# Two graph layers on one core: the index map written in the first node pass, weights loaded at the start, and three reorderings

## The chip, the cores and the metric

The kernel runs on one of the eight cores of a Trainium2 chip. Its engines are TensorE (PE; its weight loads are shown apart as PEld), VectorE (DVE), ScalarE (ACT), GpSimd (POOL) and SyncE (SP), which only issues DMAs here. Each engine works through its own list of instructions in order and waits on semaphores for the others. The metric is the device time in microseconds (us), less is better.

## The reference

For 100,000 nodes with 128 features and 25,000 edges sorted by their destination, two residual layers are computed:

```
h = relu(layernorm(x));  x = x + attention(h, edges)           # 4 heads, softmax over each node's edges and its loop
h = relu(layernorm(x));  x = x + gru(messages(h, edges), h)    # message = h[src] @ message_W[edge type] + b, summed by dst
```

The attention's loop edges give every node at least its own value `h @ W`, so only nodes that receive an edge need the softmax. In the second layer the GRU's input part is its bias for a node without incoming messages.

## The kernel before, in words

The kernel is written by hand as a sequence of stages. In a stage each engine has its own list, and a barrier ends the stage (`end_phase`). Within a stage a helper `walk(beats, (at, count, body), ...)` sets the order: in beat b it calls, in the order in which the stages are listed, every `body(n)` with `at(n) <= b`. `lag(k)` puts item n into beat n + k. So the order of the tuples in a `walk` is the order on that engine within a beat.

- **Opening, four blocks (lines 151 to 504).** The first loads source, destination and type of the edges into `rows_i` (SP, lines 157 to 160), and counts whether the destinations are unsorted; beside it POOL makes, eight times, 12,500 rows of 16 numbers, and ACT stores them to `home` in DRAM (lines 173 to 191). `home` maps a node to the row that holds its features. The second block only works on unsorted edges. The third computes `keep` and `end_row` (is the neighbouring edge of the same destination) and the index tiles `src_idx`, `dst_idx`, `end_idx`. The fourth loads all weights (SP, line 413), splits biases into bf16 parts, transposes weights, and makes the masks CUT, REACH, `tile_cut`.
- **First node pass (lines 507 to 741).** 196 chunks of 512 nodes: SP loads X (`load`, 16 buffers) and, 26 beats later, stores a record of 544 KB per chunk (`store`); DVE takes statistics and adds, ACT normalizes, PE transposes and multiplies by W. POOL meanwhile scatters new numbers into `home` for the nodes that receive edges (line 578, 196 DMAs) and gathers from it `src_home` (line 584, 196 DMAs).
- **Attention and the GRU of nodes without messages (lines 744 to 1241).** 196 beats of node chunks: ACT `norms`, PE `transposes` into P_T, ACT `relus` out of P_T, PE `gates` (R, N, Z), ACT `sigmoids` (R, then Z), DVE `reset_gate`, ACT `tanhs`, DVE `h_minus_n`, POOL `z_times`, DVE `mix`, PE `tr_out`, DVE `add_out`. Interleaved: 49 edge chunks (POOL gathers them; DVE `scale`, PE `scaled_cols`, DVE scan `accumulate` into ACC, PE `acc_rows`, DVE `add_edges`, `edge_stats`), and seven batches of softmax work, each a serial chain between PE, DVE and ACT.
- **Messages (lines 1244 to 1473).** 49 chunks of 512 edges: POOL gathers sources, DVE multiplies by eight type masks (line 1344), PE sums eight products (line 1445) and one for the bias (1447), DVE scans (`total`, line 1355), PE makes the gate products (`gate_mm`, lines 1456 to 1463), DVE and ACT the GRU, PE transposes out (`tr_out`, line 1470), DVE adds the residual (`add_rows`, line 1384), POOL scatters to `out` (line 1323).

P_O, the bank that `tr_out` of the messages writes, exists once, so it waits until `add_rows` of the chunk before has read it:

```python
def tr_out(c):
    pe.wait_ge(summed, c + 1)
    if c:
        pe.wait_ge(x_out, c)
```

P_T, the bank of attention's transposes, also exists once: `transposes(c)` waits for `relu` of c - 1.

## Time and profile before

| | us |
|---|---|
| runs shown, median (lowest to highest) | 2597.6 (2593.17 to 2600.01) |
| the profiled execution | 2595.85 |
| its span, first to last instruction | 2594.1 |
| opening, until the first node pass | 104.75 |
| first node pass | to 768.2 |
| attention | to 1805.6 |
| messages | to the end |

Over the whole span PE is busy 79%, DVE 73%, POOL 68% and ACT 63%. These shares are means over stages with different limits. The page's 40 slices show for PE 0 and 1 in the first two slices, 7 and 8 up to attention's end, and 9 in the messages; the granted clock (PEclk) is 6 to 9 tenths in the node pass and 9 after it.

### The profile page before, as it was taken

How to read it: one execution, taken by the hardware profiler on the slowest of the kernel's cores; microseconds unless marked ns; L12 is line 12 of the kernel's file. 1: busy time of each engine (PE TensorE's matmuls, PEld its weight loads, DVE VectorE, ACT ScalarE, POOL GpSimd, SP SyncE). 2: the span in 40 equal slices, each digit the busy share in tenths (PEclk: the TensorE clock that was granted, in tenths of full speed). 3: DMA queues.
4: the chain of work that ended last, by engine and by line, in shares of the span. 5: the costliest groups of instructions: out<-in, count | busy, mean ns of one | idle time of the engine just before them, and what ended most of it. 6: DMA issues, size and time to landing. Idle time of an engine off the chain costs nothing. (4 is left out here: it accounts for less than half of the span.)

```text
span 2594.1 us, 35345 instructions
## 1 busy us (share of the span) xinstructions
PE 2059.3 (79%) x8381; PEld 1212.2 (47%) x8381; DVE 1897.1 (73%) x5050; ACT 1636.9 (63%) x3505; POOL 1769.2 (68%) x1452
## 2 busy tenths in 40 slices
PE   0287788788847788878787888886899999999994
PEld 0166666666633454545454545453444444444442
DVE  0588777877745688898888898886666766776672
ACT  0188887888757887878787878785543443444430
POOL 2477777774018887878787878333588888888863
PEclk9987876877679999999999999998899999999997
DMA  2357877877665555556565656443422322223210
GB/s 106 100 186 270 269 259 250 270 264 258 233 245 151 156 165 157 166 155 173 144 175 145 178 146 178 127 126 118 117 76 79 87 86 86 87 88 88 82 31 22
DMA packets 302111, 395.57 MB, mean 152 GB/s; under 512 B 38090, under 2 KB 197678, under 8 KB 301906
## 3 DMA queue, kind: packets, MB, share of 16 engines
q1 hardware_dynamic: 260098, 318.98, 38.2%
q0 software_dynamic: 40768, 67.94, 10.6%
q10 hardware_dynamic: 1040, 6.40, 0.6%
q8 instruction: 70, 1.15, 0.2%
q14 instruction: 135, 1.11, 0.1%
HBM read 200.50 MB, written 195.46 MB: 153 GB/s over the span
## 5 line engine op out<-in xcount | busy, mean ns | idle before, releaser
L1323 POOL DMA_INDIRECT out<-mOUT,end_idx x196 | 395.1, 2016 | 121.3 <-DVE mOUT L1384 63.9
L735 PE MATMUL nP_W<-W_all,nHT 128*128 128x136 f32 x1568 | 309.2, 355 | 111.3 <-ACT nHT L703 100.3
L886 POOL TENSOR_TENSOR gD<-gZ,gD 128x512 f32<-128x512 f32 x196 | 265.4, 1354 | 165.6 <-DVE gD L912 162.0
L735 PEld LDWEIGHTS nP_W<-W_all,nHT 128*128 128x128 f32 x1568 | 259.9, 243 | 187.9 <-ACT nHT L703 186.6
L1445 PE MATMUL mP<-mHM,msgW_sb 128*128 128x512 f32 x784 | 345.8, 594 | 0.0
L1112 ACT ACTIVATE gHN<-gXR 128x128 f32<-128x128 f32 x784 | 321.1, 484 | 18.8 <-DMA gXR<-half_rows 18.8
L695 ACT ACTIVATE nHN<-nX,nRN 128x128 f32<-128x128 f32 x784 | 321.3, 486 | 0.0
L879 POOL DMA_INDIRECT gDR<-half_rows,dst_idx x196 | 218.1, 1113 | 59.7 <-issue 56.7
L876 POOL DMA_INDIRECT gVS<-half_rows,src_half x196 | 226.0, 1153 | 37.8 <-issue 34.9
L1313 POOL DMA_INDIRECT mXS<-half_rows,src_home x196 | 202.6, 1034 | 70.0 <-issue 59.1
L1344 DVE SCALAR_TENSOR_TENSOR mHM<-mTYPE,mHS 128x512 f32<-128x512 int32 x392 | 239.6, 674 | 9.6 <-ACT mHS L1408 9.5
L584 POOL DMA_INDIRECT nHOMES<-home,src_idx x196 | 196.2, 1001 | 66.0 <-issue 63.6
L668 DVE TENSOR_TENSOR nREC<-nP_W,nX 128x512 f32<-128x512 f32 x196 | 135.1, 689 | 143.0 <-PE nP_W L735 141.5
L1445 PEld LDWEIGHTS mP<-mHM,msgW_sb 128*128 128x128 f32 x784 | 149.5, 191 | 187.9 <-issue 186.6
L578 POOL DMA_INDIRECT home<-nVALUE,end_idx x196 | 191.5, 977 | 64.5 <-issue 63.6
L1165 PE MATMUL gP<-gHT,whh_T 128*128 128x512 f32 x392 | 212.0, 624 | 0.0
L1132 ACT ACTIVATE gZ<-gP,bsum 128x512 f32<-128x512 f32 x196 | 134.3, 685 | 120.3 <-PE gP L1171 107.5
L1168 PE MATMUL gP<-gHT,whh_T 128*128 128x512 f32 x392 | 209.4, 617 | 0.7 <-DVE gNN L906 0.3
L1158 PE MATMUL gP<-ident,gHN 128*128 128x128 f32 x784 | 126.2, 285 | 94.7 <-ACT gHT L1121 69.0
L1171 PE MATMUL gP<-gHT,whh_T 128*128 128x512 f32 x392 | 201.4, 595 | 0.0
L906 DVE SCALAR_TENSOR_TENSOR gNN<-gP,bhh,gR 128x512 f32<-128x512 f32 x196 | 145.8, 744 | 64.1 <-PE gP L1168 38.3
L1408 ACT ACTIVATE mHS<-mP 128x512 f32<-128x512 f32 x49 | 29.3, 597 | 246.8 <-PE mP L1437 246.8
(226 smaller groups left out, 4383.3 us busy)
## 6 DMA issues: line engine op xcount, KB each, us to landing
half_rows<-nREC SPq DMA_DIRECT2D x196, 544.0 KB
gXR<-half_rows SPq DMA_DIRECT2D x196, 260.0 KB, 4.4
nX<-in_x SPq DMA_DIRECT2D x196, 256.0 KB, 3.0
out<-gOUT SPq DMA_DIRECT2D x196, 256.0 KB
half_rows<-gXE SPq DMA_DIRECT2D x49, 272.0 KB, 2.4
mXD<-half_rows SPq DMA_DIRECT2D x49, 260.0 KB, 4.0
mTYPE<-e_type SPq DMA_DIRECT2D x49, 256.0 KB, 3.2
mKP<-e_keep SPq DMA_DIRECT2D x49, 256.0 KB, 3.5
```

The costliest lines, as they stand in the source:

```text
L695: i = act.activation(HN[c % 2][:, j, :], X[c % 16][:, j, :], ACT.Identity, bias=RN[q % 2][:, 0, c % QUAD, j, 1:2], scale=RN[q % 2][:, 0, c ...
L735: i = pe.matmul(P[:, j // 2, j % 2 * WCOLS:(j % 2 + 1) * WCOLS], HT[c % 2][:, j * ROWS:(j + 1) * ROWS], W_all[:, :], start=False, stop=(j ...
L876: pool.indirect_dma_start(out=VS[b][:, j, :], out_offset=None, in_=node_halves, in_offset=bass.IndirectOffsetOnAxis(ap=src_half[:, t:t + 1 ...
L879: pool.indirect_dma_start(out=DR[b][:, j, :], out_offset=None, in_=table, in_offset=bass.IndirectOffsetOnAxis(ap=dst_idx[:, t:t + 1], axis=0),
L886: pool.tensor_tensor(D[c % 3][:, :], Z[c % 2][:, :], D[c % 3][:, :], ALU.mult).then_inc(zdiff, 1)
L1112: i = act.activation(HN[c % 2][:, j, :], XR[c % XDEEP][:, j, 0:F], ACT.Identity, bias=XR[c % XDEEP][:, j, F + 1:F + 2], scale=XR[c % XDEEP ...
L1165: pe.matmul(P_R[:, :], whh_T[:, 0, :], HT[c % 4][:, :], start=True, stop=True).then_inc(gate_r, 1)
L1168: pe.matmul(P_N[:, :], whh_T[:, 2, :], HT[c % 4][:, :], start=True, stop=True).then_inc(gate_n, 1)
L1313: pool.indirect_dma_start(out=XS[b][:, j, :], out_offset=None, in_=half_rows, in_offset=bass.IndirectOffsetOnAxis(ap=src_home[:, t:t + 1], ...
L1323: pool.indirect_dma_start(out=out, out_offset=bass.IndirectOffsetOnAxis(ap=end_idx[:, t:t + 1], axis=0), in_=OUT[b][:, j, :], in_offset=No ...
L1344: dve.scalar_tensor_tensor(HM[ETYPES * b + t][:, :], TYPE[k][:, :], float(t), HS[c % 3][:, :], ALU.is_equal, ALU.mult).then_inc(masked, 1)
L1445: pe.matmul(P_M[:, :], msgW_sb[:, t, :], HM[ETYPES * (c % 2) + t][:, :], start=(t == 0), stop=False).then_inc(msg_used, 1)
```

## The change

The map `home` is no longer written in the opening. The first node pass writes it, in ten pieces of 80 x 2000 numbers that POOL makes in two buffers and SP stores between the loads of X (beats 6 to 15), and POOL's scatters into `home` start when all ten have landed. ACT issues the 13 weight loads in the first block of the opening, and the third and fourth block become one (the small declarations move with it). In attention, ACT puts `relus` between the R and the Z sigmoid, PE puts `acc_rows` behind the gate products, and DVE puts `add_edges` and `edge_stats` behind `reset_gate`. In the messages PE puts `tr_out` behind `gate_mm`.

```diff
                 def _(act):
-                    for k in range(8):
-                        act.wait_ge(numbers, k + 1)
-                        act.dma_start(home[k * (N // 8):(k + 1) * (N // 8), :].rearrange("(p n) w -> p n w", p=125),
-                                      homes[k % 2][:, :, :]).then_inc(home_stored[k % 2], 16)
+                    act.wait_ge(cleared, 1)
+                    pass_on(act, cleared)
+                    for o, i in loads:
+                        with nc.allow_non_contiguous_dma(reason="small"):
+                            act.dma_start(o, i).then_inc(w_landed, 16)
...
-                    for k in range(8):
-                        if k >= 2:
-                            pool.wait_ge(home_stored[k % 2], 16 * (k // 2))
-                        pool.iota(homes[k % 2][:, :, :], [[2, N // 1000], [0, HOME]], base=2 * k * (N // 8),
-                                  channel_multiplier=2 * (N // 1000)).then_inc(numbers, 1)
...
+                    dve.memset(bias_all[:, :], 0.0).then_inc(cleared, 1)
...
+                    dve.wait_ge(idx_ps, 1)
+                    for k, o in enumerate((src_idx, dst_idx, end_idx)):
+                        dve.tensor_copy(o[:, :], bank[4 + k][0:ROWS, 0:EDGE_TILES])
+                    dve.tensor_scalar(src_half[:, :], bank[4][0:ROWS, 0:EDGE_TILES], 2.0, 1.0, ALU.mult, ALU.add)
                     dve.wait_ge(keep_landed, 16 * HEADS)
...
+            FRESH = ring("nFRESH", 2, [80, N // 800, HOME], I32)
...
+                    def set_home(k):
+                        sp.wait_ge(numbers, k + 1)
+                        sp.dma_start(home.rearrange("(p n) w -> p n w", p=80)[:, k * (N // 800):(k + 1) * (N // 800), :],
+                                     FRESH[k % 2][:, :, :]).then_inc(home_set[k % 2], 16)
+
-                    walk(NODE_CHUNKS + 30, (lag(0), NODE_CHUNKS, load), (lag(26), NODE_CHUNKS, store))
+                    walk(NODE_CHUNKS + 30, (lag(6), 10, set_home), (lag(0), NODE_CHUNKS, load), (lag(26), NODE_CHUNKS, store))
...
+                    for k in range(10):
+                        if k >= 2:
+                            pool.wait_ge(home_set[k % 2], 16 * (k // 2))
+                        pool.iota(FRESH[k % 2][:, :, :], [[2, N // 800], [0, HOME]], base=2 * k * (N // 800),
+                                  channel_multiplier=2 * (N // 80)).then_inc(numbers, 1)
                     pool.wait_ge(values, 1)
+                    for i in range(2):
+                        pool.wait_ge(home_set[i], 80)
...
-                         (value_beat(2), EDGE_CHUNKS, add_edges), (value_beat(3), EDGE_CHUNKS, edge_sums),
+                         (value_beat(3), EDGE_CHUNKS, edge_sums),
...
-                         (value_beat(2), EDGE_CHUNKS, edge_stats), (logit_beat, EDGE_CHUNKS, value_gap),
-                         (lag(7), NODE_CHUNKS, reset_gate), (chain(4), BATCHES, keep_omega),
+                         (logit_beat, EDGE_CHUNKS, value_gap),
+                         (lag(7), NODE_CHUNKS, reset_gate), (value_beat(2), EDGE_CHUNKS, add_edges), (value_beat(2), EDGE_CHUNKS, edge_stats), (chain(4), BATCHES, keep_omega),
...
-                         (lag(7), NODE_CHUNKS, sigmoids), (lag(5), NODE_CHUNKS, relus), (chain(2), BATCHES, exps))
+                         (lag(7), NODE_CHUNKS, sigmoid_r), (lag(5), NODE_CHUNKS, relus), (lag(7), NODE_CHUNKS, sigmoid_z),
+                         (chain(2), BATCHES, exps))
...
-                    walk(BEATS, (value_beat(2), EDGE_CHUNKS, acc_rows), (value_beat(0), EDGE_CHUNKS, spreads),
+                    walk(BEATS, (value_beat(0), EDGE_CHUNKS, spreads),
...
-                         (chain(3), BATCHES, last_sum), (chain(4), BATCHES, omega_cols),
+                         (chain(3), BATCHES, last_sum), (chain(4), BATCHES, omega_cols), (value_beat(2), EDGE_CHUNKS, acc_rows),
...
-                    walk(BEATS, (lag(8), EDGE_CHUNKS, tr_out), (lag(6), EDGE_CHUNKS, gate_mm), (lag(5), EDGE_CHUNKS, messages), (lag(3), EDGE_CHUNKS, transposes))
+                    walk(BEATS, (lag(6), EDGE_CHUNKS, gate_mm), (lag(8), EDGE_CHUNKS, tr_out), (lag(5), EDGE_CHUNKS, messages), (lag(3), EDGE_CHUNKS, transposes))
```

PE in the messages, one beat before the change (`mP` are the PSUM banks, `mHM` the masked sources, `mHOT` the bias selector, `mHN` the normalized rows, `mD` the GRU's result):

```order
L1447 MATMUL mP<-mHOT,msgb_parts 128x512
L1437 MATMUL mP<-ident,mHN 128x128 x8
L1470 MATMUL mP<-ident,mD 128x128 x4
L1456 MATMUL mP<-mHD,whh_T 128x512 x2
L1457 MATMUL mP<-mHD,whh_T 128x512
L1462 MATMUL mP<-mMS,wih_T 128x512 x2
L1463 MATMUL mP<-mMS,wih_T 128x512
```

The same beat with the change (lines are 12 lower there):

```order
L1435 MATMUL mP<-mHOT,msgb_parts 128x512
L1425 MATMUL mP<-ident,mHN 128x128 x8
L1444 MATMUL mP<-mHD,whh_T 128x512 x2
L1445 MATMUL mP<-mHD,whh_T 128x512
L1450 MATMUL mP<-mMS,wih_T 128x512 x2
L1451 MATMUL mP<-mMS,wih_T 128x512
L1458 MATMUL mP<-ident,mD 128x128 x4
```

The four output transposes (`mD`) moved from ahead of the six gate products to behind them; the messages of the next chunk follow.

PE in attention, a beat with an edge chunk, before (`gACC` is the scanned sum of the edges, `gHN` the normalized rows, `gHT` the transposed ones, `gD` the GRU's result):

```order
L1232 MATMUL gP<-ident,gACC 128x128 x4
L1158 MATMUL gP<-ident,gHN 128x128 x4
L1165 MATMUL gP<-gHT,whh_T 128x512
L1168 MATMUL gP<-gHT,whh_T 128x512
L1171 MATMUL gP<-gHT,whh_T 128x512
L1178 MATMUL gP<-ident,gD 128x128 x4
```

And with the change:

```order
L1146 MATMUL gP<-ident,gHN 128x128 x4
L1153 MATMUL gP<-gHT,whh_T 128x512
L1156 MATMUL gP<-gHT,whh_T 128x512
L1159 MATMUL gP<-gHT,whh_T 128x512
L1220 MATMUL gP<-ident,gACC 128x128 x4
L1166 MATMUL gP<-ident,gD 128x128 x4
```

The transposes of the edge sums moved from the head of the beat to behind the three gate products.

ACT in attention, one beat before the change (`gNN` tanh, `gHN` the four normalizations, `gR` and `gZ` the sigmoids, `gHT` the relu):

```order
L1136 ACTIVATE gNN<-gNN,bih 128x512
L1112 ACTIVATE gHN<-gXR 128x128 x4
L1128 ACTIVATE gR<-gP,bsum 128x512
L1132 ACTIVATE gZ<-gP,bsum 128x512
L1121 ACTIVATE gHT<-gP 128x512
```

And with the change:

```order
L1123 ACTIVATE gNN<-gNN,bih 128x512
L1096 ACTIVATE gHN<-gXR 128x128 x4
L1112 ACTIVATE gR<-gP,bsum 128x512
L1105 ACTIVATE gHT<-gP 128x512
L1119 ACTIVATE gZ<-gP,bsum 128x512
```

The relu (`gHT`) and the Z sigmoid changed places.

## Rows read from the trace of the kernel before

**Rows 1.** Stages: stretch, length, busy PE PEld DVE ACT POOL, clock, DMA share, GB/s.
```profile
0.00:60.45 60.45, 0.00 (x0) 0.00 (x0) 0.82 (x3) 0.00 (x0) 15.07 (x16) 1.00 0.28 111
...
71.13:104.75 33.62, 5.03 (x22) 3.51 (x22) 16.54 (x52) 0.00 (x0) 8.01 (x11) 1.00 0.22 57
104.75:768.20 663.45, 517.22 (x2744) 393.13 (x2744) 503.24 (x2339) 517.68 (x1229) 388.58 (x395) 0.77 0.73 248
768.20:1805.60 1037.40, 842.57 (x3598) 488.15 (x3598) 858.89 (x1862) 818.36 (x1639) 759.91 (x639) 0.97 0.54 153
```

**Rows 2.** Timeline, opening stage: start, length, engine, line, operation, shapes, [idle before <-releaser].
```profile
13.63 1.78 POOL L190 IOTA homes<- 125x1600 int32 x1 [8.41 <-DMA home<-homes]
14.25 26.42 SPq L159 DMA_DIRECT2D rows_i<-in_edge_type  x1
...
60.46 0.56 DVE L199 CAST rows_f<-rows_i 98x768 f32<-98x768 int32 x1 [58.71 <-DMA rows_i<-in_edge_type]
```

**Rows 3.** Timeline of VectorE, third and fourth stage of the opening.
```profile
77.33 0.43 DVE L338 SCALAR_TENSOR_TENSOR end_row<-end_row,rows_f 98x256 f32<-98x256 f32 x1
...
88.66 0.75 DVE L447 TENSOR_SCALAR att_blk<-head_of,att_col 128x4 f32<-128x4 f32 x2 [7.21 <-DMA msgb_all<-in_L_gnn_message_b]
...
97.91 0.62 DVE L479 TENSOR_SCALAR CUT<-KEEP 112x896 f32<-112x896 f32 x1
```

**Rows 4.** DMA issues of the first 150 us: name, count, KB each, us to landing.
```profile
nX<-in_x SPq DMA_DIRECT2D x25, 256.0 KB, 2.7
```

**Rows 5.** Timeline of VectorE, first node pass: statistics of chunk 10.
```profile
118.08 0.86 DVE L604 BATCH_NORM_STATS2 nST<-nX 128x6 f32<-128x128 f32 x4
```

**Rows 6.** Busy time, 620 to 640 us (columns as in Rows 1).
```profile
620.00:640.00 20.00, 16.17 (x92) 12.60 (x90) 15.48 (x70) 16.78 (x41) 3.25 (x4) 0.79 0.77 271
```

**Rows 7.** Waits, 1100 to 1600 us: engine, line <- releaser: total us, times, longest.
```profile
PE gP L1232 <- DVE gACC L1050: 43.8, 27, 2.8
...
POOL gD L886 <- DVE gD L912: 37.1, 27, 4.7
```

**Rows 8.** Timeline of PE and ACT, attention without gathers: one beat.
```profile
1720.45 0.63 PE L1158 MATMUL gP<-ident,gHN 128*128 128x128 f32 x4
...
1725.01 0.63 PE L1158 MATMUL gP<-ident,gHN 128*128 128x128 f32 x4 [0.48 <-ACT gHT L1121]
...
1728.26 0.69 ACT L1132 ACTIVATE gZ<-gP,bsum 128x512 f32<-128x512 f32 x1 [0.68 <-PE gP L1171]
```

**Rows 9.** Busy time of attention's last 19 beats.
```profile
1702.10:1788.49 86.39, 76.03 (x332) 44.33 (x331) 73.66 (x150) 72.36 (x148) 31.77 (x25) 1.00 0.37 111
```

**Rows 10.** Timeline of PE, a beat of attention with softmax work.
```profile
1278.93 0.66 PE L1232 MATMUL gP<-ident,gACC 128*128 128x128 f32 x4 [2.79 <-DVE gACC L1050]
```

**Rows 11.** Timeline of PE, messages: end of three chunks' messages, one output transpose.
```profile
1861.78 0.39 PE L1447 MATMUL mP<-mHOT,msgb_parts 24*128 24x512 bf16 x1
...
1875.58 0.39 PE L1447 MATMUL mP<-mHOT,msgb_parts 24*128 24x512 bf16 x1
...
1878.01 0.63 PE L1470 MATMUL mP<-ident,mD 128*128 128x128 f32 x4 [1.02 <-DVE mOUT L1384]
...
1890.59 0.39 PE L1447 MATMUL mP<-mHOT,msgb_parts 24*128 24x512 bf16 x1
```

**Rows 12.** Source view of line 1470: what PE sat idle for, us, times.
```profile
  DVE mOUT L1384: 55.8, 48
```

**Rows 13.** Timeline of PE, messages, last beats.
```profile
2538.52 0.63 PE L1470 MATMUL mP<-ident,mD 128*128 128x128 f32 x4 [2.05 <-DVE mOUT L1384]
...
2555.22 0.63 PE L1470 MATMUL mP<-ident,mD 128*128 128x128 f32 x4 [2.05 <-DVE mOUT L1384]
```

**Rows 14.** Timeline of POOL and VectorE, messages.
```profile
1822.64 1.50 POOL L1313 DMA_INDIRECT mXS<-half_rows,src_home  x1 [0.30 <-issue]
...
1878.17 4.89 DVE L1344 SCALAR_TENSOR_TENSOR mHM<-mTYPE,mHS 128x512 f32<-128x512 int32 x8
...
1878.82 5.14 POOL L1323 DMA_INDIRECT out<-mOUT,end_idx  x1 [16.95 <-DVE mOUT L1384]
```

More of the change, by code:

```diff
@@ L127, in wide @@
             return P[0:ROWS, 0:EDGE_TILES].rearrange("p (h t) -> p h t", h=2)
+        W_all = sb("W_all", [F, WCOLS])
+        whh_T = sb("whh_T", [F, 3, F])
+        wih_T = sb("wih_T", [F, 3, F])
+        bih = sb("bih", [F, 3])
+        bhh = sb("bhh", [F, 3])
+        bsum = sb("bsum", [F, 3])
+        bias_parts = sb("bias_parts", [PARTS, 2, WCOLS], BF16)
+        ones_bf = sb("ones_bf", [PARTS, 128], BF16)
+        msgW_sb = sb("msgW_sb", [F, ETYPES, F])
+        msgb_parts = sb("msgb_parts", [PARTS * ETYPES, F], BF16)
+        minus_half = sb("minus_half", [128, TILES])
+        type_id = sb("type_id", [PARTS * ETYPES, 1])
+        one = sb("one", [1, 1])
+        choose = sb("choose", [LANES, BT, F])
+        KEEP = sb("KEEP", [LANES, BATCHES, ROWS])
+        CUT = sb("CUT", [LANES, BATCHES, ROWS])
+        REACH = sb("REACH", [LANES, BATCHES, ROWS])
+        tile_cut = sb("tile_cut", [1, BATCHES, LANES])
         with ExitStack() as ectx:
@@ L146, in build @@
             dst_row = tmp("dst_row", [HALF, 2, ROWS])
-            homes = [tmp(f"homes{i}", [125, N // 1000, HOME], I32) for i in range(2)]
-            pads, landed, dst_stored, near_landed, const_set, ident_set, in_f, near_set, flagged, counted, total, cols_ps, numbers = map(
-                new_sem, "pads landed dst_stored near_landed const_set ident_set in_f near_set flagged counted total cols_ps numbers".split())
-            home_stored = [new_sem(f"home_stored{i}") for i in range(2)]
+            wt_rows = tmp("wt_rows", [F, 6, F])
+            att_col = tmp("att_col", [F, 2])
+            head_of = tmp("head_of", [F, HEADS])
+            att_blk = tmp("att_blk", [F, 2, HEADS])
+            W_T = tmp("W_T", [F, F])
+            G = PARTS * ETYPES
+            bias_all = tmp("bias_all", [PARTS, 2 * WCOLS])
+            msgb_all = tmp("msgb_all", [G, F])
+            part_of = tmp("part_of", [G, PARTS])
+            kept = tmp("kept", [LANES, BATCHES, ROWS])
+            split = [(tmp(f"part{i}", [P, w], BF16), tmp(f"left{i}", [P, w]), tmp(f"chosen{i}", [P, w]))
+                     for i, (P, w) in enumerate(((PARTS, 2 * WCOLS), (G, F)))]
+            type_sum = tmp("type_sum", [G, 1])
+            loads = [(W_all[:, 0:F], W), (wt_rows[:, 0:3, :], w_ih.rearrange("(g o) k -> o g k", g=3)),
+                     (wt_rows[:, 3:6, :], w_hh.rearrange("(g o) k -> o g k", g=3)),
+                     (msgW_sb[:, :, :], msg_W.rearrange("t k o -> k t o")),
+                     (att_col[:, 0:1], att_src.rearrange("h (c a) -> (h c) a", a=1)),
+                     (att_col[:, 1:2], att_dst.rearrange("h (c a) -> (h c) a", a=1)),
+                     (bih[:, :], b_ih.rearrange("(g p) -> p g", g=3)), (bhh[:, :], b_hh.rearrange("(g p) -> p g", g=3))]
+            loads += [(bias_all[:, j * WCOLS:j * WCOLS + F], bias.partition_broadcast(PARTS)) for j in range(2)]
+            loads += [(msgb_all[k * ETYPES:(k + 1) * ETYPES, :], msg_b) for k in range(PARTS)]
+            w_landed = nc.alloc_semaphore(name="w_landed")
+            pads, landed, dst_stored, near_landed, const_set, ident_set, in_f, near_set, flagged, counted, total, cols_ps, cleared = map(
+                new_sem, "pads landed dst_stored near_landed const_set ident_set in_f near_set flagged counted total cols_ps cleared".split())
             with nc.Block() as block:
@@ L345, in _ @@
-                @block.tensor
-                def _(pe):
-                    pe.wait_ge(in_f, 1)
-                    pe.wait_ge(dst_set, 1)
-                    pe.wait_ge(end_set, 1)
-                    for h in range(2):
-                        pe.transpose(wide(bank[4])[:, h, :], rows_f[:, S_, h, :], ident[0:HALF, 0:HALF])
-                        pe.transpose(wide(bank[5])[:, h, :], dst_row[:, h, :], ident[0:HALF, 0:HALF])
-                        i = pe.transpose(wide(bank[6])[:, h, :], end_row[:, h, :], ident[0:HALF, 0:HALF])
-                    i.then_inc(idx_ps, 1)
@@ L540, in build @@
             norm0, tr0, relu0, wmm, x1, vals = map(sem, "norm0 tr0 relu0 wmm x1 vals".split())
-            values, home_sent, home_got = map(sem, "values home_sent home_got".split())
+            values, numbers, home_sent, home_got = map(sem, "values numbers home_sent home_got".split())
+            home_set = [sem(f"home_set{i}") for i in range(2)]
             def x1_at(c):
```

107 lines of the change are left out of this document (28 added, 79 removed).

## Prediction

> **What bounds the kernel now.** The busy time by stage comes first [rows 1]: in the opening's 60.45 us no engine but POOL does anything worth a number, and the DMA share is 0.28; the stretch to 104.75 has VectorE busy half the time. So 105 us pass before the first node is touched. The timeline says why [rows 2]: VectorE waits 58.71 us for the edge lists, because SP needs 26.42 us to get one 40-element load away, while POOL's makers of `home` wait for the stores to `home`. Those stores set the stage, the edges only sit behind them. Next the waits of attention [rows 7]: PE waits for the scan of edges, 43.8 us in 27 waits of 500 us; POOL waits for VectorE's `h_minus_n` 37.1 us. POOL has no other wait of size there, so 7.4% is all the room it has. A beat without edge work [rows 8] is 4.56 us (1720.45 to 1725.01): the next transposes wait 0.48 us for the relu, and ACT's Z sigmoid, behind which that relu stands, waited 0.68 us for the Z product. Last the messages: PE's chunk takes 13.80 us when the output transposes don't wait (1861.78 to 1875.58) and 15.01 us when they do (1875.58 to 1890.59), with one wait of 1.02 us for `add_rows` between [rows 11]. It waits so 48 times [rows 12].
>
> **The change part by part.** All against the profiled execution: 2595.85 us, its span 2594.1; the runs' median is 2597.6, 0.07% above, which I ignore.
>
> *Opening, edges.* Without the `home` stores the edge loads share the queues only with the weights. The weights' 13 loads made VectorE wait 7.21 us [rows 3]; they and the edge loads now start at about 2 us, so I put the edges' landing at 2 + 7.2 = 9.5 us instead of 60.46 [rows 2]: -51. Bounds: a 256 KB load lands in 2.7 us [rows 4], so not before 6; if both sets go one after the other, 16. That is -44 to -54.
>
> *Opening, one block instead of two.* VectorE ends `end_row` at 77.76 and starts the weights at 88.66 [rows 3]; in between lie a barrier and the loads, which are now done. The four index copies then stand between the weights and CUT, about 0.3 us each by the 0.43 of the operation on 256 columns: -10.9 + 1.2 = -9.7. POOL's masks start with the block and keep their distance; that block is 33.62 us long [rows 1] and VectorE reaches the masks 6 us into it.
>
> *`home` in the node pass.* POOL makes ten pieces; 1.78 us for 1600 numbers [rows 2] gives 2.2 us for 2000. SP's loads of X from chunk 6 on stand behind the stores, one each, and with two buffers a piece waits for the store two before it. In the opening the stores ran at 111 GB/s at a DMA share of 0.28 [rows 1], which is 396 GB/s if all engines took part; a 640 KB store then lands about 1 us after a 256 KB load's 2.7, in 3.7 us, and two pieces take 2.2 + 3.7 = 5.9. Chunk 10's load goes out behind the fifth, at 15 us, and lands at 18, while VectorE took its statistics 13.3 us into the stage [rows 5]: 4.7 us late, and chunk 15's similarly. I take +4. If the stores keep 111 GB/s, 6.4 MB take 58 us and chunk 15 lands at 61; at the pass's 3.04 us per chunk (92 PE instructions in 20 us, 14 a chunk [rows 6]) it is wanted at 13.3 + 5 x 3.04 = 28.5, so +32. The lower bound is 0. POOL's scatters and gathers start about 30 us later in the stage; before, they end some 625 us into the span [rows 6], 520 into the stage, and it lasts 663 [rows 1], which hides them with 110 us to spare.
>
> The Trainium skill ("DMA: Bandwidth & Descriptors", "Why a DMA increments its semaphore by 16 and not by 1") says that a transfer runs on the largest number of DMA engines up to 16 that divides its slowest dimension: 5 for the old pieces of 125 rows, 16 for the new ones of 80. The old share of 0.28 agrees; no run shows the 80. By it this term is the +4, without it the +32.
>
> *Attention.* Three moves with one answer. `acc_rows` no longer stops PE at a beat's head: 43.8/27 = 1.62 us for each of 49 edge chunks [rows 7], in one softmax beat 2.79 [rows 10]. The relu goes into the 0.68 us in which ACT idles before the Z sigmoid, so the 0.48 us wait goes [rows 8]. `add_edges` no longer delays `h_minus_n`. What is late next is POOL: while edges are gathered its waits are 7.4% of the time, and a beat cannot lose more than that. The stage is 1037 us [rows 1], its last 86 [rows 9] without gathers; 7.4% of 951 is 70 us. I take somewhat under half, 31, since POOL's waits sit mostly in the softmax beats, where VectorE's serial chain stays. In the last 19 beats POOL is free, VectorE is busy 73.66 of 86.39 us and ACT 72.36 [rows 9]; I take two thirds of the 12.7 us between, 9. Together -40, bounds 0 and -83. The Z sigmoid comes at most one relu later; its reader `z_times` stands a beat behind.
>
> *Messages.* The gate products don't need P_O. They start right behind the normalized transposes, their first half covers the scan, and the output transposes find `add_rows` done. The wait goes, and PE runs at the 13.80 us it already showed: 1.21 us for about 44 beats is -53. The last two beats take 16.70 us (2538.52 to 2555.22, waits of 2.05 us [rows 13]) and should fall to 13.80 as well: -6. Together -59. VectorE then sets nothing: its masks take 4.89 us [rows 14] and its waits shrink. POOL's eight descriptor builds per chunk are the next limit. One scatter lasted 5.14 us because it ran into the masks and ended 0.9 us after them; a gather that ran into masks took 1.50 [rows 14]. The free time between masks falls from 10.1 to 8.9 us, and POOL needs the 0.9 and seven builds of about 1.37, 10.5 us. The last gather then runs under the masks, which I price at nothing, as the 1.50 says.
>
> The Trainium skill ("SBUF — State Buffer", "Who interferes with whom") says that a VectorE instruction with two SBUF inputs, as each mask is, keeps GpSimd instructions that read SBUF out completely. The scatter agrees, the gather of 1.50 does not. By the rule the gather under the masks would be held until they end, which is the second rival below.
>
> Sum: -51 - 9.7 + 4 - 40 - 59 = -155.7, so 2595.85 - 155.7 = 2440 us.
>
> **The rivals.** *POOL holds attention.* It has no idle time outside the softmax beats, and what PE and ACT win there becomes its lag. Only the last 9 us are gained: 2440 + 31 = 2471. For it: 7.4%; against: the 2.79 us PE wait lies in a softmax beat.
> *A gather is held under the masks.* Then in a chunk POOL finishes the held build in 0.9 us, and the seventh after it must start before the next masks, 0.3 + 6 x 1.37 later: 0.9 + 8.5 + 4.89 = 14.3 us a chunk, 0.5 x 44 = 22 us given back: 2462. The held scatter speaks for it, the gather against.
> *The `home` stores stay at 111 GB/s.* +32 in place of +4: 2468. Against: the share of 0.28.
> *Attention takes all of POOL's room*: -83 in place of -40, 2397.
> *Slower: PE falls to its lower clock in the messages.* The node pass shows a mean grant of 0.77 between 1.2 and 2.4 GHz [rows 1]. At 1.2 GHz a chunk of 13.80 us takes 27.6. With twelve of the 49 chunks there, 12 x 13.8 = 166 us eat the whole gain: 2606. Against: the beats of 13.80 us without any wait ran at full speed.
> That the edges land as late as before, because the weights now fill the queue, is the 16 us bound above and no rival of its own.
>
> **How the numbers follow.** Forecast 2440: 0.53. POOL in attention 2471: 0.17. Held gather 2462: 0.12. `home` stores 2468: 0.08. All of POOL's room 2397: 0.08. Lower clock 2606: 0.02. A difference under 0.3% (8 us) can't be told from none here. The five cases below 2475 are 5 to 8% faster; slower 0.02, same 0.01, faster 0.97. The range reaches from the 2397 case to the highest of the small rivals, 2471, with the opening's 7 us and as much for two of them at once: 2396 to 2485.
>
> **What would show it.** Right: the node pass starts 44 us into the span; SP shows no DMA issue of over 10 us before it; chunk 10's statistics come about 18 us into the pass; line 1470's transposes (12 lines lower) wait for nothing and PE's chunks are 13.8 us apart; in attention PE waits for the scan nowhere at a beat's head, and a plain beat is 4.0 to 4.3 us. Wrong: a plain beat of 4.56, POOL without any wait in attention while PE and ACT gain idle time; chunks of 14.3 us with a gather of 5 us; X loads 30 us late; a granted clock below 1 in the messages. If attention gains under 10 or over 70 us, or the opening ends later than 55, the forecast is wrong.

## The result, and the profile after

The changed kernel takes 2491.9 us (median of 4 runs, 2485.6 to 2496.9); the kernel before takes 2598.8 beside it (4 runs). The ratio is 0.957, interval 0.955 to 0.960: 107 us less, where 156 were forecast, so 2492 lies 52 us above the forecast and 7 above its range. The profiled executions, from which all stages and rows are read, took 2485.55 us and 2595.85 and differ by 110. Times are microseconds throughout.

The stages of the changed kernel, columns as in [rows 1]:

```profile
0.00:53.80 53.80, 6.54 (x30) 4.99 (x30) 26.82 (x65) 0.00 (x0) 9.26 (x19) 1.00 0.17 45
53.80:732.05 678.25, 528.79 (x2744) 402.17 (x2744) 504.47 (x2340) 518.52 (x1229) 409.83 (x406) 0.78 0.75 252
732.05:1756.30 1024.25, 864.15 (x3598) 497.15 (x3598) 832.13 (x1862) 809.43 (x1639) 773.71 (x639) 0.93 0.56 155
1756.30:2483.80 727.50, 681.34 (x2009) 323.72 (x2009) 514.92 (x784) 301.08 (x637) 573.40 (x392) 0.96 0.31 87
```

Against [rows 1] (the messages took 788.5 before):

| stage | before | after | change | forecast |
|---|---|---|---|---|
| opening | 104.75 | 53.8 | -50.9 | -60.7 |
| node pass | 663.45 | 678.25 | +14.8 | +4 |
| attention | 1037.4 | 1024.25 | -13.1 | -40 |
| messages | 788.5 | 727.5 | -61.0 | -59 |

**Opening.** Lines of its timeline, for [rows 2, 3]:

```profile
4.56 4.14 SPq L199 DMA_DIRECT2D rows_i<-in_dst  x1
9.41 3.18 SPq L199 DMA_DIRECT2D rows_i<-in_edge_type  x1
16.25 0.56 DVE L234 CAST rows_f<-rows_i 98x768 f32<-98x768 int32 x1 [14.22 <-DMA rows_i<-in_edge_type]
26.84 3.59 DVE L391 CAST rows_f<-rows_i 98x768 f32<-98x768 int32 x1 [3.07 <-PEq L108]
26.91 3.10 POOL L370 MEMSET choose<- 112x3584 f32 x1
31.40 4.07 POOL L386 TENSOR_SCALAR_AFFINE_SELECT choose<-choose 112x3584 f32<-112x3584 f32 x1
31.65 4.10 DVE L395 CAST near_f<-near_i 98x512 f32<-98x512 int32 x1 [0.89 <-DMA near_i<-e_dst]
```

The 26.42 us issue is gone, but the lists land at 16.25 and not at 9.5: two of SP's small loads still took 4.14 and 3.18 us to be issued. And the cast that took 0.56 at 16.25 takes 3.59 in the next block, beside a POOL instruction of 3.10; the next one takes 4.10 beside a selection of 4.07. In the kernel before these stood in different blocks.

**Node pass.** First the statistics of chunk 10 [rows 5] and the first output of the changed kernel, then that output in the kernel before; below them the DMA issues from 53.82 to 94 us:

```profile
78.04 0.87 DVE L588 BATCH_NORM_STATS2 nST<-nX 128x6 f32<-128x128 f32 x4 [2.86 <-DMA nX<-in_x]
82.76 0.68 DVE L652 TENSOR_TENSOR nREC<-nP_W,nX 128x512 f32<-128x512 f32 x1
```

```profile
124.15 0.69 DVE L668 TENSOR_TENSOR nREC<-nP_W,nX 128x512 f32<-128x512 f32 x1 [3.85 <-PE nP_W L735]
```

```profile
home<-nFRESH SPq DMA_DIRECT2D x10, 625.0 KB, 5.4
nX<-in_x SPq DMA_DIRECT2D x19, 256.0 KB, 5.7
```

Chunk 10's statistics come 24.2 us into the pass, the first output 28.9; before, these were 13.3 and 19.4. In these 40 us 10.4 MB are moved, 259 GB/s; a load takes 5.7 us where it took 2.7 [rows 4].

**Attention.** Waits of 860 to 1560 us in the changed kernel (waiting engine and line, releaser: total, times, longest); [rows 7] showed 500 us of it:

```profile
ACT gNN L1123 <- DVE gNN L890: 97.7, 63, 5.4
DVE gD L900 <- POOL gD L870: 57.5, 43, 3.8
PE gP L1205 <- DVE gVS L1024: 47.5, 34, 3.3
POOL gD L870 <- DVE gD L896: 37.1, 17, 4.8
```

POOL's wait in the same part of the stage before, 900 to 1600 us, then the busy times of both stretches (columns as in [rows 1]):

```profile
POOL gD L886 <- DVE gD L912: 51.1, 37, 4.7
```

```profile
900.00:1600.00 700.00, 580.25 (x2528) 340.13 (x2529) 618.50 (x1367) 560.20 (x1120) 567.31 (x480) 0.98 0.57 161
```

```profile
860.00:1560.00 700.00, 601.27 (x2538) 351.07 (x2538) 597.57 (x1377) 557.17 (x1124) 581.79 (x481) 0.93 0.58 162
```

PE's wait for the scan is gone. In its place ACT waits for VectorE's reset gate, VectorE for POOL's Z product, and PE for VectorE's scaled values. A plain beat now mostly takes 3.5 to 5.0 us, but some take 8 to 10. One of these, 8.24 us long from PE's transposes at 1461.38 to the next ones:

```profile
1459.25 1.04 POOL L860 DMA_INDIRECT gVS<-half_rows,src_half  x1 [0.16 <-issue]
1460.60 1.37 POOL L863 DMA_INDIRECT gDR<-half_rows,dst_idx  x1 [0.30 <-issue]
1462.28 1.00 POOL L860 DMA_INDIRECT gVS<-half_rows,src_half  x1 [0.30 <-issue]
1463.58 1.00 POOL L863 DMA_INDIRECT gDR<-half_rows,dst_idx  x1 [0.30 <-issue]
1464.60 1.27 POOL L870 TENSOR_TENSOR gD<-gZ,gD 128x512 f32<-128x512 f32 x1
1465.90 0.69 DVE L900 TENSOR_TENSOR gD<-gD,gNN 128x512 f32<-128x512 f32 x1 [3.24 <-POOL gD L870]
1467.86 1.11 PE L1205 MATMUL gP<-ident,gVS 128*128 128x128 f32 x4 [3.30 <-DVE gVS L1024]
1468.49 0.72 ACT L1123 ACTIVATE gNN<-gNN,bih 128x512 f32<-128x512 f32 x1 [1.84 <-DVE gNN L890]
```

The sigmoid that the Z product needs ends at 1461.5 and POOL's first pair of gathers at 1462.0, but POOL hands out a second pair before the product. VectorE stands 3.24 us behind it, then PE and ACT stand behind VectorE. What the short beats win, these give back: 24 beats take 124 to 129 us in mid-stage in both kernels.

**Messages.** Two of PE's chunk ends, for [rows 11]; then a gather and the masks beside it, for [rows 14]; then POOL's first gathers of the 11th and the 41st chunk, and two additions with the scatter that follows each:

```profile
1992.16 0.38 PE L1435 MATMUL mP<-mHOT,msgb_parts 24*128 24x512 bf16 x1
2005.96 0.38 PE L1435 MATMUL mP<-mHOT,msgb_parts 24*128 24x512 bf16 x1
```

```profile
2091.21 5.91 POOL L1301 DMA_INDIRECT mXS<-half_rows,src_home  x1 [0.30 <-DVE mOUT L1372]
2091.35 4.89 DVE L1332 SCALAR_TENSOR_TENSOR mHM<-mTYPE,mHS 128x512 f32<-128x512 int32 x8
```

```profile
1828.17 0.67 DVE L1372 TENSOR_TENSOR mOUT<-mP,mXD 128x512 f32<-128x512 f32 x1
1829.79 5.14 POOL L1311 DMA_INDIRECT out<-mOUT,end_idx  x1 [16.00 <-DVE mOUT L1372]
1839.21 1.05 POOL L1301 DMA_INDIRECT mXS<-half_rows,src_home  x1 [0.30 <-issue]
...
2277.71 1.05 POOL L1301 DMA_INDIRECT mXS<-half_rows,src_home  x1 [0.30 <-issue]
...
2352.57 0.67 DVE L1372 TENSOR_TENSOR mOUT<-mP,mXD 128x512 f32<-128x512 f32 x1
2391.39 1.02 POOL L1311 DMA_INDIRECT out<-mOUT,end_idx  x1 [0.30 <-issue]
```

PE takes 13.80 us a chunk, as forecast. But POOL takes (2277.71 - 1839.21) / 30 = 14.6. The first scatter of the first chunk starts 1 us after its addition, that of the 39th 38 us after it; in the kernel before this gap is 0.87 to 1.00 us up to the 47th chunk. POOL is now the slower engine, and the buffers between it and the others hide it until the chunks run out.

### The profile page after: what moved, and what is told of

Same layout as the page of the kernel before. It is cut to its first block and busy times, and to the rows that moved or that the text cites. A ratio compares the mean times of both kernels' runs of the same rounds, so it can differ in the third digit from the quotient of the medians.

```text
span 2483.8 us, 35326 instructions
## 1 busy us (share of the span) xinstructions
PE 2080.8 (84%) x8381; PEld 1228.0 (49%) x8381; DVE 1878.3 (76%) x5050; ACT 1629.0 (66%) x3505; POOL 1766.2 (71%) x1454
## 5 line engine op out<-in xcount | busy, mean ns | idle before, releaser
L719 PE MATMUL nP_W<-W_all,nHT 128*128 128x136 f32 x1568 | 316.6, 361 | 106.5 <-ACT nHT L687 95.0
L719 PEld LDWEIGHTS nP_W<-W_all,nHT 128*128 128x128 f32 x1568 | 266.7, 249 | 184.5 <-ACT nHT L687 183.9
L1311 POOL DMA_INDIRECT out<-mOUT,end_idx x196 | 286.8, 1463 | 84.3 <-issue 57.0
L1301 POOL DMA_INDIRECT mXS<-half_rows,src_home x196 | 286.6, 1462 | 70.0 <-issue 58.5
L860 POOL DMA_INDIRECT gVS<-half_rows,src_half x196 | 244.2, 1246 | 38.0 <-issue 37.1
L1156 PE MATMUL gP<-gHT,whh_T 128*128 128x512 f32 x392 | 219.4, 643 | 26.0 <-DVE gNN L890 25.3
L1123 ACT ACTIVATE gNN<-gNN,bih 128x512 f32<-128x512 f32 x196 | 141.2, 720 | 136.0 <-DVE gNN L890 135.4
L1153 PE MATMUL gP<-gHT,whh_T 128*128 128x512 f32 x392 | 214.6, 631 | 0.0
L900 DVE TENSOR_TENSOR gD<-gD,gNN 128x512 f32<-128x512 f32 x196 | 134.0, 684 | 104.9 <-POOL gD L870 104.7
L1159 PE MATMUL gP<-gHT,whh_T 128*128 128x512 f32 x392 | 209.6, 617 | 0.0
L588 DVE BATCH_NORM_STATS2 nST<-nX 128x6 f32<-128x128 f32 x784 | 168.4, 277 | 19.0 <-DMA nX<-in_x 19.0
```

Of the source, the lines that this page charges most:

```text
L719: i = pe.matmul(P[:, j // 2, j % 2 * WCOLS:(j % 2 + 1) * WCOLS], HT[c % 2][:, j * ROWS:(j + 1) * ROWS], W_all[:, :], start=False, stop=(j ...
L860: pool.indirect_dma_start(out=VS[b][:, j, :], out_offset=None, in_=node_halves, in_offset=bass.IndirectOffsetOnAxis(ap=src_half[:, t:t + 1 ...
L1153: pe.matmul(P_R[:, :], whh_T[:, 0, :], HT[c % 4][:, :], start=True, stop=True).then_inc(gate_r, 1)
L1156: pe.matmul(P_N[:, :], whh_T[:, 2, :], HT[c % 4][:, :], start=True, stop=True).then_inc(gate_n, 1)
L1301: pool.indirect_dma_start(out=XS[b][:, j, :], out_offset=None, in_=half_rows, in_offset=bass.IndirectOffsetOnAxis(ap=src_home[:, t:t + 1], ...
L1311: pool.indirect_dma_start(out=out, out_offset=bass.IndirectOffsetOnAxis(ap=end_idx[:, t:t + 1], axis=0), in_=OUT[b][:, j, :], in_offset=No ...
```

## The experiments

All are timed beside the kernel before (2599.8 to 2601.8 us in the five sets). "The stage" is attention, 1037.3 us before and 1024.3 after. Its time is read from one profile of each kernel; profiles of kernels in which attention is the same lie within 5 us with the old order (three) and 6 us with the new (six), and the means of these groups differ by 10.5 instead of 13.

**1. Attention's moves alone** (the kernel before with the three moves of attention).

> The kernel before with the three moves of attention alone. Theory P (POOL holds attention: in a cycle of 24 beats its 28 pairs of gathers, 24 products and 7 roots and the gaps between them are 120 of 127 us, so what PE and ACT win turns into POOL's lag): the stage of 1037 us loses about 13, as it did in the changed kernel, 2598.8 - 13 = 2586; the cycles of 24 beats stay at 125 to 128 us and only beats after the last gather get shorter. Theory D (the moves alone bring the forecast 40, and the changed kernel lost 27 of them to something that came with its other edits): 2559. Theory O (the new order itself costs what it brings, because VectorE's reset gate now stands behind more work): also about 2586, so this run tells D from the two others only.

2590.0 us, ratio 0.995 (0.992 to 0.997), 10 us less. The stage is 1024.0 us, to 0.3 us what it is in the changed kernel. D falls: none of the other edits took the missing 27 us.

**2. One move taken back.** In the changed kernel one entry of the engine's order goes back to its old place:

```
PE:  undo_pe    + (value_beat(2), EDGE_CHUNKS, acc_rows) first, not behind gates
ACT: undo_act   + sigmoid_z(c) right behind sigmoid_r(c), relus after both
DVE: undo_dve   + add_edges, edge_stats in front of h_minus_n and reset_gate
```

> The changed kernel with the transposes of the edge sums (acc_rows) back at the head of PE's beat. Theory P (POOL and VectorE turn what PE wins into a wait of ACT and VectorE): PE's 43 us of waits for the scan come back in 500 us, but the stage of 1024 us grows by under 8, 2492 to 2500. Theory D (the forecast: this wait was a real part of the beat): plus 20 to 40, 2512 to 2532.

> The changed kernel with the Z sigmoid back in front of the relu. Theory P: the stage grows in its last 28 beats, where POOL is free, from about 4.4 us a beat towards 4.56, 4 to 6 us, and by no more than 5 in the beats with gathers, 2494 to 2503. Theory D: 0.48 us in each of 196 beats, up to 90 us, 2520 to 2580.

> The changed kernel with the addition and the statistics of the edges back in front of h - n and the reset gate on VectorE. Theory P: 2489 to 2500. Theory O, in the form that the new order of VectorE costs something (the tanh waits 135 us for the reset gate in the changed kernel): the stage gets shorter by 10 to 20, 2472 to 2482. Theory D: plus 10 to 20, 2502 to 2512.

2533.6, 2500.5 and 2495.7 us; the stage is 1079.3, 1043.0 and 1033.0. So taking one back costs 55, 19 and 9 us of the stage, some 82 in all, where the three together bring 13. By the whole time it is 42, 9 and 4, of which only the first has an interval clear of the changed kernel's. P falls by undo_pe, though its times for the other two hold; D falls by those two, and O by undo_dve: no theory had the moves depend on each other. The other two without PE's move are worse than no move at all; the two without ACT's, 1043.0 against 1037.3, are no better than none. In undo_pe PE sits idle for the scan longer than ever (its source view: releaser, us over the stage, times; 158.9 in 98 before, 1.5 in 5 after):

```profile
  DVE gACC L1034: 237.9, 97
```

**3. PE's move alone** (the kernel before, `acc_rows` behind the gate products, nothing else).

> The kernel before with one of attention's moves alone: acc_rows behind PE's gate products. The stage was 1037 us with no move, 1079 without this one beside the other two, 1043 with this and VectorE's, 1033 with this and ACT's, 1024 with all. Theory A (this move is the gain, and the others cost a part of it): stage 1005 to 1020, 2567 to 2583. Theory N (taken alone it only turns PE's wait into a later one, and the three pay only together): stage 1030 to 1045, 2592 to 2607.

2635.0 us, ratio 1.013 (1.009 to 1.017): slower than before, stage 1076.4. Both theories fall, N in its size. VectorE's wait in it (source view of `add_edges`, and one instance):

```profile
  PE gP L1232: 61.6, 37
```

```profile
1208.84 0.69 DVE L1057 TENSOR_TENSOR gXE<-gP,gDR 128x512 f32<-128x512 f32 x1 [2.32 <-PE gP L1232]
1209.45 0.68 DVE L912 TENSOR_TENSOR gD<-gHT,gNN 128x512 f32<-128x512 f32 x1
```

PE no longer waits at its beat's head, so its transposes come late in the beat, and now VectorE stands at `add_edges` until they do, with `h_minus_n` and the reset gate, for which POOL and ACT wait, queued behind. Before, `add_edges` never waited; in the changed kernel it waits 1.2 us in all, since it stands behind the reset gate. So PE's move needs another beside it: with VectorE's the stage is 1043.0 (undo_act), with ACT's 1033.0 (undo_dve), where `add_edges` waits 21.6 us in 25 times. ACT's move alone and VectorE's alone were not run.

**4. Less work on POOL, on VectorE, on both.** A fourth of the gathers of destination rows left out of the kernel before and of the changed one; three fourths of the edge statistics; both (what these leave out isn't computed); and a sixth of the Z products given to VectorE.

```
 if j < TILES - 1:  indirect_dma_start(out=DR[b][:, j, :] ...)     # before_light, after_light
 bn_stats(ST[g % 2][:, 0, :], ...)   in place of j = 0..3          # dve_light
 if c % 6 == 5:  the Z product on VectorE, in front of mix          # z_dve
```

> The kernel before with the fourth of every four gathers of destination rows left out in attention (49 of 196, so a part of the attention logits and values is not computed). It takes 49 x (1.11 + 0.30) = 69 us off POOL. Theory P: before the change POOL was nearly full too, but PE's waits for the scan and the relu were the next limit: a plain beat of 4.56 us is PE's and ACT's, so the stage loses 10 to 25 us, 2575 to 2589. Theory O (POOL was never the bound): within 8 us of 2599.

> The changed kernel with the same 49 gathers left out. Theory P: with 69 us of POOL's work gone the three moves can show: the stage of 1024 us loses 40 to 65, 2427 to 2452, clearly more than the kernel before loses by the same cut. Theory O (VectorE's order is the bound: POOL waits for h - n, ACT for the reset gate): within 10 us of 2492.

> The changed kernel with every sixth product Z x (h - n) of attention made by VectorE, 33 of 196: POOL loses 33 x 1.34 = 44 us, VectorE gains 33 x 0.68 = 22 us. The products taken are those that stood behind two pairs of gathers. Theory P: the stage loses 20 to 40 us, 2452 to 2472. Theory O: VectorE is the bound, so it gets longer by 10 to 22 us, 2502 to 2514.

> The changed kernel with three of the four statistics of each chunk of edges left out in attention (147 of 196), so that part of the normalization of the edges isn't computed: 147 x 0.28 = 41 us less on VectorE, nothing less on POOL. Theory P: the stage of 1024 us loses under 10, 2482 to 2492. Theory V (VectorE and POOL wait for each other inside the beat, so either one's work is worth about a third of its length, as POOL's 69 us were worth 23): 10 to 18 less, 2474 to 2482. Theory O (VectorE alone): 30 to 41 less, 2451 to 2462.

> The changed kernel with both cuts in attention: a fourth of the gathers of destination rows and three fourths of the edge statistics left out (their results are not computed). Alone they took 22.8 and 16.3 us off the stage of 1024. Theory V (POOL and VectorE form one ring, and each one's work counts for about a third): the cuts add, stage 981 to 990, 2448 to 2456. Theory M (two separate bounds, of which the longer one shows): 998 to 1003, 2465 to 2470. Theory J (each held up the other, so together they free more): under 975, below 2443.

| | taken off POOL / VectorE | stage | change | median |
|---|---|---|---|---|
| before_light | 69 / 0 | 1013.0 | -24.3 | 2575.1 |
| after_light | 69 / 0 | 1001.5 | -22.8 | 2466.4 |
| z_dve | 44 / -22 | 1000.8 | -23.5 | 2471.5 |
| dve_light | 0 / 41 | 1008.0 | -16.3 | 2466.8 |
| both_light | 69 / 41 | 968.4 | -55.9 | 2434.2 |

POOL counts, so O falls; but 69 us less are worth only 23, and to the kernel before as much as to the changed one, so P falls in the form "POOL is full and that is all". V has each alone (dve_light by its stage; its median of -25 lies between V and O); J has both: together they free 17 us more than the sum. So POOL and VectorE hold up each other. The waits show where, in a ring of `h_minus_n` on VectorE, the Z product on POOL and `mix` on VectorE. With both cuts its two waits still stand, 860 to 1560 us:

```profile
POOL gD L871 <- DVE gD L897: 59.9, 39, 5.1
DVE gD L901 <- POOL gD L871: 52.5, 40, 3.7
```

**5. Gathers handed out evenly.** 

```
 gather(u): t, half = u // 2, u % 2;  beat SPAN * u // (2 * BT)
```

> The changed kernel with attention's 392 gathers handed out one by one over the beats (two or three a beat) instead of in pairs (one pair or two pairs a beat). POOL's work is the same. Theory B (it is the burst of two pairs, in front of the next Z product, that makes the beats of 8 to 10 us; POOL's total isn't the bound): no beat of over 8 us outside the softmax, the 24 beats fall from 126.4 to 120 to 124, 2450 to 2480. Theory P (POOL is full by its sum, 97%): a cycle stays at 125 to 127 us, 2487 to 2496.

2489.0 us (2476 to 2491), stage 1022.0. B falls: the beat of two pairs is where the lag shows, not what makes it.

**6. The messages' move alone.**

> The kernel before with the messages' one move alone. The theory of the forecast (PE's wait for the addition goes and POOL still keeps up): chunks of 13.80 us instead of 15.01 and a shorter end, 2598.8 - 60 = 2539. Rival H (gathers held under the masks set the beat): 14.3 us a chunk, 2561.

2543.9 us, ratio 0.977 (0.973 to 0.981), 57 us less; the stage is 731.3 instead of 788.5. H falls for the time.

**7. Two output buffers instead of four in the messages**, in the changed kernel and in the kernel before.

```
- OUT = ring("mOUT", 4, ...)      + OUT = ring("mOUT", 2, ...)
- wait_ge(scattered[c % 4], ...)  + wait_ge(scattered[c % 2], ...)
```

> The changed kernel with two buffers for the messages' output rows instead of four. In the changed kernel the first scatter of a chunk starts 1 us behind its addition at the beginning and 38 us behind it at chunk 40: POOL's chunks are 14.68 us apart, PE's 13.80. Theory L (POOL is already the slower one, as the rival of the held gather had it, and the buffers hide its lag): with room for one chunk of lag less than 27 us, VectorE waits for the scatters from about chunk 16 on and PE's chunks go to 14.5 to 14.8 us until the gathers end at chunk 40, 24 x 0.9 = +15 to +25, 2507 to 2517. Theory E (the lag is harmless and POOL would catch up by itself): 13.80 us in all chunks, 2488 to 2496.

> The kernel before with the same two buffers. There the first scatter of a chunk starts 0.98 us behind its addition in all chunks up to the 47th, so POOL doesn't lag. Theory L: no change, chunks of 15.01 us, within 8 us of 2600. If the buffers themselves cost something, it shows here: over 2608.

2518.4 us (2514.5 to 2522.1), 26 more than the changed kernel, and the messages take 763.9 in the profile instead of 727.5; in the kernel before 2602.4 beside 2601.8, ratio 1.000 (0.998 to 1.002). PE in the changed kernel with two buffers, then VectorE's addition:

```profile
2046.98 0.39 PE L1435 MATMUL mP<-mHOT,msgb_parts 24*128 24x512 bf16 x1
2060.78 0.38 PE L1435 MATMUL mP<-mHOT,msgb_parts 24*128 24x512 bf16 x1
2076.11 0.39 PE L1435 MATMUL mP<-mHOT,msgb_parts 24*128 24x512 bf16 x1
2091.53 0.39 PE L1435 MATMUL mP<-mHOT,msgb_parts 24*128 24x512 bf16 x1
...
2145.05 0.69 DVE L1372 TENSOR_TENSOR mOUT<-mP,mXD 128x512 f32<-128x512 f32 x1 [4.99 <-DMA out<-mOUT,end_idx]
```

L holds, a little later and dearer than said: 13.80 up to the 21st chunk, then 15.1 to 15.6, since VectorE also awaits the landing.

**8. `choose` made in the first block.** Its memset and selection go from the last block of the opening to the first.

> The changed kernel with the memset and the selection of `choose` made by POOL in the first block, where POOL has nothing else to do. Theory S (VectorE's casts of 3.59 and 4.10 us are stretched by these two POOL instructions, which run beside them): the casts take about 0.56 and 0.43 us, the node pass begins about 6.7 us earlier, 47 us into the span, 2485. Theory T (the casts are slow because the lists are being stored and loaded at that time): the casts stay at 3.6 and 4.1 us and nothing moves, 2492.

2483.7 us, ratio 0.956 (0.952 to 0.961). VectorE's timeline:

```profile
26.29 0.57 DVE L392 CAST rows_f<-rows_i 98x768 f32<-98x768 int32 x1 [3.07 <-PEq L108]
...
30.78 0.43 DVE L396 CAST near_f<-near_i 98x512 f32<-98x512 int32 x1 [3.60 <-DMA near_i<-e_dst]
```

S holds: both casts are back at 0.57 and 0.43. The node pass begins at 49.3 instead of 53.8, 4.5 us and not 6.7, since the second cast now waits 3.60 us for its rows. Of the 4.5, 0.5 are the lists, which landed at 15.7 here, so the casts are worth 4.0.

**9. Weights behind the edge lists.** ACT's first load waits for the lists: `act.wait_ge(landed, 145)`.

> The changed kernel with ACT's thirteen loads of weights asked for only when the edge lists have landed. Theory Q (ACT's small loads hold up SP's, of which one took 4.14 and one 3.18 us to get away): the lists land at 9 to 11 us instead of 16.2, the weights at about 18, and the node pass begins 5 to 7 us earlier, 47 to 49 us into the span, 2486. Theory R (SP's own loads, a word at a time in the last row, take this long by themselves): the lists land at 14 to 16.5 us and the node pass begins at 52 to 55, 2490 to 2494.

2493.9 us, ratio 0.958 (0.954 to 0.962), no change. VectorE's timeline:

```profile
12.38 0.56 DVE L235 CAST rows_f<-rows_i 98x768 f32<-98x768 int32 x1 [10.35 <-DMA rows_i<-in_edge_type]
19.14 0.29 DVE L237 CAST near_f<-near_i 98x256 f32<-98x256 int32 x1 [6.20 <-DMA near_i<-e_dst]
```

The lists land at 12.4, between the theories: 3.9 us were the weights', the rest is SP's own. But the weights then collide with the next load, which VectorE awaits 6.20 us, and the pass begins at 52.6.

**10. `home` later.** `lag(6)` becomes `lambda k: 16 + 2 * k` for the ten stores.

> The changed kernel with the ten stores to home at beats 16, 18, ... 34 of the node pass instead of beats 6 to 15, behind the sixteen loads of X that fill the buffers. Theory F (in the first 40 us the ten stores, 6.4 MB, and the sixteen loads, 4.1 MB, share what the DMA engines move, about 260 GB/s, so the loads come late and the first output of the pass lags by 9.5 us and then by 14): the first output comes about 19 us into the pass instead of 29, the pass takes about 664 us instead of 678, 2478. Theory G (the stores cost what they cost wherever they stand, or the gathers of home, which then end later, hold the pass): pass 672 to 690 us, 2486 to 2500.

2483.7 us (2472 to 2490), ratio 0.954 (0.949 to 0.958), not told apart from the changed kernel. The first output:

```profile
73.00 0.69 DVE L652 TENSOR_TENSOR nREC<-nP_W,nX 128x512 f32<-128x512 f32 x1 [3.86 <-PE nP_W L719]
```

That is 19.7 us into the pass, as F says, chunk 10's statistics are back at 13.6, and the 49th output is 7 us early; yet the pass takes 676.7, in G's range. F has the fill right; how much of the gain the end keeps is not told by one profile. The pass of the changed kernel took 670.4 to 691.2 us in twelve profiles, at a mean granted clock of 0.72 to 0.80.

**11. Three of these together:** `z_dve`, `choose_early`, `late_home`.

> The changed kernel with three edits together: a sixth of attention's Z products on VectorE, `choose` made in the first block, and the stores to home at beats 16 to 34. Theory S (they lie in three stages and add): 2492 - 20 - 6 - 6, 2455 to 2464. Theory C (the node pass gives its part back, since it runs at the lower clock for a share of the time and what it saves at its start it loses to the clock): 2464 to 2472.

2454.8 us (2450 to 2461), ratio 0.944 (0.940 to 0.948), clear of the changed kernel's interval: the fastest version with all of the work. S holds by the sum, at the lower end of its range; what `late_home` adds to it isn't told apart.

## Why the prediction was right and wrong

The shortfall by the profiled runs is 155.7 - 110.3 = 45.4: 9.8 in the opening, 10.8 in the node pass, 26.9 in attention, and -2 in the messages.

*Messages: the term is right, its limit was priced wrongly.* The wait goes, PE runs at the 13.80 us that it had shown. But the step "which I price at nothing" failed: gathers are held under the masks as scatters are, up to 5.9 us, not 1.50 [rows 14]. Of 196 gathers 16 took over 3 us, before none, and their mean rose from 1034 to 1462 ns, while the scatters' fell from 2016 to 1463. The 1.50 was no fair sample: that gather began 1.3 us into a chunk's eight masks (they start at 1821.37), while all 33 held gathers and scatters of the changed kernel began between 0.2 us ahead of the first mask and 0.7 us behind its start. The rival of the held gather put POOL at 14.3 us a chunk, and it is 14.6. It had POOL's pace nearly right and the time wrong, because 0.8 us a chunk over some 40 chunks fit into the buffers. That the forecast of -59 held against -61 is luck in this point: with fewer buffers the price falls due (experiment 7), and with more chunks it should, which no run shows.

*Attention: the step that failed* is "Three moves with one answer", and behind it "somewhat under half" of POOL's 7.4%: the term was -40, and the stage gave -13. A wait at the head of PE's beat [rows 7] was priced as a loss of the beat. Experiment 3 shows that it was a place where slack was kept: removed alone, it reappears on VectorE, and the stage takes 39 us more. By experiment 2 the moves don't add. And POOL's free time was taken as room that PE's and ACT's gain could fill. In 700 us of both kernels, with the same 155 pairs of gathers, POOL's waits for VectorE fell from 51.1 to 37.1 us, but its busy time rose from 567.3 to 581.8: the gathers of source rows went from 1124 to 1234 ns there. Over the whole stage those of more than 1.3 us went from 39 to 69 of 196, and 68 of the 69 run beside VectorE's `mix`. So in mid-stage what the waits lost was paid back in the same engine. Experiment 4 shows that POOL's work and VectorE's both count, and the waits name the ring between them: `h_minus_n` on VectorE, the Z product on POOL behind its gathers, and `mix` on VectorE. The rival "POOL holds attention" gave -9 for this stage, 4 us from what was measured, for a reason half right.

*The last beats.* Without gathers the forecast was -9 for the last 19 beats; between the starts of PE's transposes they took 83.4 us instead of 90.1, -6.7.

*`home`: mechanism right, term mis-sized.* Stores and loads were priced one after the other, at 396 GB/s for a store. Together they got 259 GB/s; the store took 5.4 us, not 3.7, and the load 5.7. Chunk 10's statistics, forecast at 18 us into the pass, came at 24.2, and the first output 9.5 us late, which experiment 10 puts on the stores; the stage took 14.8 more. Profiles of this pass spread by some 20 us: it takes 671 us in the mean of six with the old opening and 678 in twelve with the new, a difference too uncertain to tell +4 from +15. Most of the spread goes with the granted clock. A line through these 18 times against their mean grants (0.72 to 0.80), with one slope for both groups, puts the new pass 12 us above the old at the same grant, and the two with `home` later 9 and 5 above it. That is an estimate, but by it the term was nearer 12 than 4. What the grant itself follows isn't shown. The rival in which the stores keep 111 GB/s did not come: all ten had landed 41.5 us into the pass, not 58. In the trace the packets of the old stores are five at a time for 41 of 55 us, those of the new ones most often 16.

*Opening: the landing was mis-sized, one cost was not seen, one saving was too small.* 16.25 instead of 9.5 (experiment 9: 3.9 of the 6.7 are the weights, the rest SP's); the bound of 16 that the text gave is what came. Two casts stretched by 6.7 us, of which 4.0 count (experiment 8), were in no term: merging two blocks put POOL's makers of `choose` beside VectorE's casts, and the text only asked when POOL's results were wanted. From the first cast to the node pass 44.3 us became 37.6; with those 4.0 the merger itself gave 10.7, not 9.7. Two of the prediction's small sums don't come out, without weight beside this: 2 + 7.2 is 9.2 and not 9.5, and a load that starts at 2 and takes 2.7 lands at 4.7, not 6.

The Trainium skill ("SBUF — State Buffer", "Who interferes with whom") says that a VectorE copy or cast in a two-port mode and GpSimd exclude each other for the whole instruction, and whoever issues first blocks the other. The rows agree with the exclusion: each cast ends 0.3 to 0.4 us after POOL's instruction does. On who goes first they are split: the second cast begins behind the selection, but the first is shown to begin 0.07 us ahead of the memset and is still the one that waits. The prediction had cited the section for the masks and not applied it to the block it merged.

*The clock rival* didn't occur in the messages (a mean grant of 0.96 in both). In attention the grant fell from 0.97 to 0.93 and PE's busy time rose from 843 to 864 us. PE wasn't what others waited for most, but the record speaks for a price. In six profiles of the new order, stretches of 24 beats (30 in mid-stage) take the less the higher the grant: 127.4 us in the mean of 14 at 0.925 to 0.94, 123.7 in five at 0.952 to 0.965, 123.0 in two at 0.97. With the old order 15 such stretches, all at 0.97 or more, take 126.5. A line through the 30 puts the fall of the mean grant, from 0.98 to 0.94, at some 4 us per 24 beats, over six such stretches some 25, nearly the missing 27. That is an estimate, and no experiment tells whether the grant makes a stretch long or a long stretch lowers the grant. So it is shown that the moves don't add and that POOL's and VectorE's work count; how the 27 us divide between them and the clock stays open.

## What to carry to other kernels

A wait seen on an engine of a full pipeline is a symptom: before pricing its removal, name who stands next in the ring, and try the moves in combinations, since one alone can cost more than it gives. An engine's free time isn't simply room for what others win, since its own work can get longer beside theirs; compare its pace with theirs per unit of work, and ask how long the buffers can hide the difference. When two blocks are merged, list what will now run at the same time on each pair of engines, and on the queues, beside what each waits for.

## What the runs showed of the hardware

- A VectorE cast of 98x768 took 0.56 us alone and 3.59 beside a POOL memset of 3.10; one of 98x512 took 0.43 alone and 4.10 beside a POOL selection of 4.07. In experiment 9 it was a comparison of two tiles that took 4.30 instead of 0.42, beside the same selection.
- In the messages of the changed kernel 16 gathers and 17 scatters, about 1.0 us alone, took 5.1 to 5.9 us and ended 0.9 us after VectorE's eight masks. Those that began more than 0.9 us into a group of masks took at most 1.6.
- In attention the variance of a chunk of edges, 128x4, takes 1.34 us in the mean of the 32 instances that fall beside POOL's Z product in the changed kernel, and 0.16 in the other 17.
- Stores to `home` from 125 rows had five packets under way at a time, those from 80 rows most often 16. Together with the loads of X the latter got 259 GB/s, and a load of 256 KB took 5.7 us instead of 2.7.
- The same node pass took 671.6 us at a mean grant of 0.80 and 691.2 at 0.72. Columns as in [rows 1], first the run with even gathers, then the one with Z products on VectorE; neither edit touches this stage:

```profile
53.71:725.27 671.56, 514.02 (x2744) 391.06 (x2744) 505.06 (x2339) 517.44 (x1229) 409.41 (x406) 0.80 0.76 254
```

```profile
52.95:744.15 691.20, 550.24 (x2744) 418.03 (x2744) 505.91 (x2340) 519.75 (x1229) 409.35 (x406) 0.72 0.74 247
```
